# Eight-head attention: score and projection products written as four 32-column products, one per column tile

**Trace summary.** One profiled execution on the slowest core, in us unless ns is written; L12 is line 12 of the kernel. 1 busy time (PEld: TensorE's weight loads), 2 busy tenths in 40 slices (PEclk: granted clock), 3 DMA queues, 4 the chain that ended last, 5 costly groups with the idle time before them and its releaser, 6 DMA issues. The chain is left out here.

```text
span 2265.9 us, 34021 instructions
## 1 busy us (share of the span) xinstructions
PE 2194.3 (97%) x11776; PEld 972.9 (43%) x11776; DVE 1814.8 (80%) x3176; ACT 1719.2 (76%) x3107; POOL 520.5 (23%) x689
## 2 busy tenths in 40 slices
PE   2999999999999999999999999999989999999998
PEld 1233232323333232333323233333327888888887
DVE  2888888888888888888888888888837777777776
ACT  1477777777877777787777777777778888888887
POOL 3113030312203030211303031130013333333331
PEclk9999999999999999999999999999999999999999
DMA  6053343516243351625334251633111112111111
GB/s 81 4 77 54 59 62 57 82 45 91 46 66 54 58 79 48 92 42 75 54 59 70 57 78 45 86 52 62 26 45 58 59 44 67 53 48 60 41 53 49
DMA packets 81646, 132.29 MB, mean 58 GB/s; under 512 B 17632, under 2 KB 50528, under 8 KB 81504
## 3 DMA queue, kind: packets, MB, share of 16 engines
q1 hardware_dynamic: 78240, 129.70, 31.9%
q10 hardware_dynamic: 3264, 0.79, 0.2%
HBM read 53.12 MB, written 17.83 MB: 31 GB/s over the span
## 5 line engine op out<-in xcount | busy, mean ns | idle before, releaser
L449 DVE TENSOR_REDUCE h_half_nmax<-h_s_ps 128x1 f32<-128x512 f32 x2048 | 1284.7, 683 | 242.5 <-PE h_s_ps L684 233.7
L600 ACT ACTIVATE h_probs<-h_st_ps 128x512 f32<-128x512 f32 x2048 | 1103.3, 599 | 359.9 <-PE h_st_ps L821 353.7
L684 PE MATMUL h_s_ps<-h_krep,h_qrep 96*128 96x512 bf16 x2048 | 794.4, 388 | 23.8 <-SPq L234 21.9
L821 PE MATMUL h_st_ps<-h_qrep,h_krep 99*128 99x512 bf16 x2048 | 778.0, 382 | 10.9 <-ACT h_probs L600 9.9
L676 PE MATMUL h_pv<-h_probs,h_vT 128*32 128x512 f32 x4096 | 546.4, 605 | 0.9 <-ACT h_probs L600 0.7
L684 PEld LDWEIGHTS h_s_ps<-h_krep,h_qrep 96*128 96x128 bf16 x2048 | 199.8, 98 | 683.4 <-DVE h_half_nmax L449 504.8
L821 PEld LDWEIGHTS h_st_ps<-h_qrep,h_krep 99*128 99x128 bf16 x2048 | 201.5, 99 | 196.5 <-issue 35.8
L1336 PE MATMUL o_s<-o_k,o_q 128*128 128x512 f32 x768 | 223.8, 427 | 8.1 <-DVE o_q L1157 5.8
L349 POOL TENSOR_SCALAR h_nparts<-h_nmax 128x16 bf16<-128x16 f32 x64 | 16.4, 256 | 927.8 <-DVE h_nmax L457 927.8
L1336 PE MATMUL o_pv<-o_pT,o_vT 128*128 128x512 f32 x768 | 207.3, 406 | 0.8 <-ACTq L1263 0.8
L1151 DVE TENSOR_TENSOR o_pT<-o_t,o_pT 128x512 fp32r<-128x512 f32 x256 | 164.5, 684 | 44.6 <-ACT o_pT L1288 42.3
(11 more groups left out here) (116 smaller groups left out, 1379.1 us busy)
## 6 DMA issues: line engine op xcount, KB each, us to landing
h_krep<-h_kp SPq DMA_DIRECT2D x96, 256.0 KB, 8.7
h_qrep<-h_qp SPq DMA_DIRECT2D x192, 128.0 KB, 6.5
x_res<-out_dram SPq DMA_DIRECT2D x24, 512.0 KB, 3.8
num<-av SPq DMA_DIRECT2D x128, 64.0 KB
rrep<-rden_dram SPq DMA_DIRECT2D x16, 512.0 KB
out_dram<-o_y SPq DMA_DIRECT2D x16, 512.0 KB
out_dram<-h_y SPq DMA_DIRECT2D x15, 512.0 KB, 2.6
o_x_in<-out_dram SPq DMA_DIRECT2D x15, 512.0 KB, 3.5
```

The source lines that it names most:

```text
L449: reduce = nc.vector.tensor_reduce(half_nmax[:, c, unit:unit + 1], s_ps[bank(2 * n + c)][:, :], AX.X, ALU.max, negate=True)
L600: nc.scalar.activation(probs[g % 2][:, j, :], st_ps[bank(n)][:, :], ACT.Exp, scale=1.0 / CH ** 0.5).then_inc(exp_done, 1)
L684: nc.tensor.matmul(s_ps[bank(n)][:, :], qrep[par][0:KS, th, head, tile * P:(tile + 1) * P], krep[par][0:KS, head, c * HALF:(c + 1) * HALF] ...
L821: nc.tensor.matmul(st_ps[bank(n)][:, :], krep[par][0:KM, head, st * P:(st + 1) * P], qrep[par][0:KM, th, head, :], start=True, stop=True). ...
```

**Starting point.**

- time, median of 3 runs: 2267.47 us
- profiled execution: its time, its span: 2267.78 us, 2265.9 us
- TensorE matmul busy: 2194.3 us (97%), 11776 records
- TensorE weight load busy: 972.9 us (43%)
- VectorE busy: 1814.8 us (80%)
- ScalarE busy: 1719.2 us (76%)
- granted TensorE clock, mean: 0.998

**Reference program.**

```
h   = group_norm(x, 32 groups) * gamma + beta
q, k, v = wq @ h + bq, wk @ h + bk, wv @ h + bv      # per head: ch x 1024
w   = softmax(q^T k * scale)                          # 1024 x 1024 per head
a   = v @ w^T
out = x + wo @ a + bo
```

**Patch.** In the eight-head layers the score products of both kinds, the key and query projections and the output projection go through a helper that writes one product of 128 stationary columns as four of 32, each into its own 32 output partitions, all with the same moving operand; the semaphore is raised by the last of the four. The value projections, the group averages, the transposes of the maxima and the one-head layers are untouched.

```diff
             def project(c, column, ready):
-                nc.tensor.matmul(misc[:, :], wg[:, column:column + P], h[:, c * HALF:(c + 1) * HALF],
-                                 start=True, stop=True).then_inc(ready, 1)
+                in_columns(misc, wg[:, column:column + P], h[:, c * HALF:(c + 1) * HALF]).then_inc(ready, 1)
...
             def project_output(c):
-                nc.tensor.matmul(misc[:, :], wo[:, 0:P], attn[:, c * HALF:(c + 1) * HALF],
-                                 start=True, stop=True).then_inc(misc_for_dve, 1)
+                in_columns(misc, wo[:, 0:P], attn[:, c * HALF:(c + 1) * HALF]).then_inc(misc_for_dve, 1)
...
+            def in_columns(to, stationary, moving):
+
+                for j in range(P // 32):
+                    columns = slice(32 * j, 32 * j + 32)
+                    product = nc.tensor.matmul(to[columns, :], stationary[:, columns], moving, start=True, stop=True)
+                return product
+
             def row_scores(n, par, quad, unit, c):
...
-                nc.tensor.matmul(s_ps[bank(n)][:, :], qrep[par][0:KS, th, head, tile * P:(tile + 1) * P],
-                                 krep[par][0:KS, head, c * HALF:(c + 1) * HALF],
-                                 start=True, stop=True).then_inc(scores_ready, 1)
+                in_columns(s_ps[bank(n)], qrep[par][0:KS, th, head, tile * P:(tile + 1) * P],
+                           krep[par][0:KS, head, c * HALF:(c + 1) * HALF]).then_inc(scores_ready, 1)
...
-                            nc.tensor.matmul(st_ps[bank(n)][:, :], krep[par][0:KM, head, st * P:(st + 1) * P],
-                                             qrep[par][0:KM, th, head, :],
-                                             start=True, stop=True).then_inc(st_ready, 1)
+                            in_columns(st_ps[bank(n)], krep[par][0:KM, head, st * P:(st + 1) * P],
+                                       qrep[par][0:KM, th, head, :]).then_inc(st_ready, 1)
```

**Forecast.** TensorE was taken to bound the eight-head layers, busy 238.7 of 240 us. Saving 118 us less 26 us for new shape changes gave net 92 us, taken as 80 for VectorE's waits: 2187 us, range 2130 to 2320.

**After the run.** The edit saved 2.9% of the run time.

The kernel takes 2202.51 us (median of 4 runs, 2201.07 to 2205.61) against 2267.24 us before it (median of 4): ratio 0.9714, 95% interval 0.9702 to 0.9726, that is 64.7 us less. The profiled execution has a span of 2200.7 us.

What follows compares the result with a forecast made beforehand.

Steps and rivals of the forecast that it cites:

- The saving on the path: Eight-head layers, TensorE: each of 512 groups saves 0.23 us for going into the 32-column shape and back, 118 us.
- The split: Around each value set: going into the 32-column shape costs 0.09 us, coming back 0.14 us, 0.23 us a group.
- Four products for one at the same pace: Score products on TensorE: four bf16 column pieces stream at once and keep nearly the 0.22 us of one product.
- The strongest way to the other side: Issuing eight instructions makes score products 0.30 us, not 0.22: 328 us added against 92 saved, about 2500 us; slower 0.31.
- New changes around the products left wide: Value projections, averages, maximum transposes: about seven full-width stretches in each of 16 images, 0.23 us each, cost 26 us.
- VectorE's waits: VectorE, at 203.3 of 240 us, may keep part of the gain waiting for scores: 80 us taken of net 92.

**Why the prediction was right in direction and range, and what each term measured.**

The forecast was 2187 us with a range of 2130 to 2320 us; measured were 2202.51 us. The kernel became 64.7 us faster where 80 us were expected.

**The main cause: TensorE no longer changes between 128-column and 32-column products.** Before, each of 512 groups of score products went into the 32-column shape for its value products and back. With all of them in 32-column shape a group that holds nothing but scores and values falls from 2.85 to 2.61 us. That it is the change of shape was shown by putting more of them in: with one kind of score product at 128 columns and the other at 32, so eight changes a group, the group took 3.47 us and the kernel 2558.35 us, 0.108 us for each change. With only the two score products next to the value products narrow, so that a group still had one change each way, the group took 2.82 us and the kernel 2253.90 us; only 13 of the 65 us came, and the long gaps had moved to the ends of the narrow run. The element type is not the cause: in the changed kernel the float32 value products still stand between bfloat16 score products, and the price is gone. The traces show one sign that goes with a change: the weights of the next product are loaded only as that product starts, where between products of one shape they are loaded 0.2 us or more earlier, during the product ahead. The Trainium skill says in "TensorEngine Tiling (Array Packing)", Key Properties, that "Changing tiling mode (not just tile) drains the TensorE". The traces agree in that the next product starts about 0.1 us late after a change; whether the engine empties in that time, or the late weight load takes it, no run here separates.

**The saving on the path, put at 118 us: right.** 0.23 us a group had been read from one group of the trace before; 0.24 us was measured, 123 us over the 511 distances from one set of value products to the next. The split, 0.09 us for the way in and 0.14 us for the way out, isn't general: with a change only behind the value products, the way out cost 0.11 us.

**Four products for one at the same pace: right.** A score product in four pieces starts 0.22 us after the last, as one product of 128 columns did. The strongest way to the other side, 0.30 us for eight instructions instead of two, didn't come about. Waits of TensorE without a releaser, 5.6 us in all, appear only in the trace after; one of them, 1.5 us, stands where other images wait for ScalarE. The page counts 59773 instructions and 2.93 MB on the instruction queue, against 34021 and 1.28 MB before; whether the waits come of that, no run shows.

**New changes around the products left wide, put at 26 us: over-sized.** Seven stretches per image had been counted, four of them transposes of maxima. A transpose adds 0.27 us to its group before (3.12 over 2.85 us) and 0.28 us after (2.89 over 2.61 us), so nothing new is paid there: it started 0.31 us behind the score product ahead of it already before, where 0.22 us is the undisturbed pace. The three others pay more than 0.23 us: value projections 0.31 us and averages 0.30 us against the 0.24 us shorter group that they would otherwise have, 32 x 0.31 + 16 x 0.30 = 15 us. That this is the shape was shown with the key, query and output projections put back to 128 columns: their groups grew by 0.30 us, half of the outputs' groups, which VectorE holds up too, by 0.15 us, and the kernel to 2218.97 us.

**VectorE's waits, put at 12 us: of the right size, without a sum behind it.** The forecast left VectorE under a tenth to spare; it went from 203.3 to 211.9 us of 240 us, which leaves 28 us, over a tenth. Its waits come in single groups. With its maxima over half of each tile, the loop, from the first value products to the last, took 12.3 us less, and the groups where it also makes the output or the statistics fell from 3.68 to 3.47 us and from 2.98 to 2.61 us. This is a balance: four groups per image fell by 17 us in all, the one that waits for the copies grew by 3 us.

**The step that was missing: a transfer of fixed length.** The copies of the next image's queries take 16 us before and after. The forecast had no term for them. TensorE covers the groups up to their first use in less time than that now, and one group per image takes 3.65 us instead of 2.61 us. With a third of these copies left out, in 13 images, it took 2.61 us and the kernel 2189.91 us: 12.6 us.

So 123 us less 15, 12 and 13 us leave 83 us, and the loop gained 66.6 us. Where the 56 us between 123 and 66.6 us were given back is read from the two timelines, each group's sum over the images set against 0.24 us less per group: 15 us at the value projections and averages; 17 us in the group that waits for the copies, as two more images have the wait than the run with fewer copies relieved; 13 us in the four groups that a lighter VectorE shortens; 7 us in the two groups behind the second value projection, most of it in three images that have a wait without a releaser there; 2 us in a group of 2.78 us per image that VectorE doesn't explain. Under 3 us are spread over the rest. The runs with fewer copies and with the lighter VectorE overlap, since the lighter VectorE made the copies' group longer (3.87 us), so their shares aren't exact. That the forecast came within 16 us is in part luck: 11 us too much for new changes stands against 17 us of copies and 7 us of single waits that had no term.

**What to carry to other kernels.**

When products of different stationary width follow each other on a busy TensorE, compare the start-to-start distances at the seams with those within a run; if the seams are longer, write the wide products in the narrow shape, and count the products that stay wide as new seams. Splitting only the neighbours moves the seams and wins little, 13 of 65 us here. Then look for what has a fixed length, a transfer above all, between a signal and its first use: a shorter loop arrives there early, and the engine that the trace names for the wait may only be the last of two.

**What the runs showed of the hardware that I had not expected.**

- A change of shape, into the narrow shape or out of it, made the next product start 0.09 to 0.11 us late behind a bfloat16 score product. A float32 product that was itself entered by a change held up the next one further. A set of 32-column value products with a change on both sides was followed after 1.00 us, with a change only behind it (one kind of score product at 128 columns) after 0.97 us, with none after 0.86 us. For a value projection of 128 columns it was 1.09, 0.99 and 0.89 us.
- A transpose of 48 columns cost 0.27 to 0.28 us in its group between two products of 128 columns or two of 32. It started 0.31 to 0.33 us behind the product ahead, as late as at a change of shape. Between a product of 128 and one of 32 columns, where a change stood anyway, it added only 0.16 us (3.63 over 3.47 us).
- Four 32-column pieces of one product, with the same moving operand, run at once: 8192 records of 386 ns mean cover 2048 products, which start 0.22 us apart.
